# Four buffers of one-hot rows, weights prepared inside their loop, and other divisions of work in the source pass and three gather passes

## The edit

Setup: the one-hot rows get four buffers (two more in the unused end of `rows`), and the weights are folded at tiles 64 to 84 of the loop on VectorE and TensorE. The node table holds the degree in place of its inverse root, copied by ScalarE; root and reciprocal are taken in `index` for the edges only. `src0`: the fourth tile of the stored first state goes from VectorE to GpSimd, and the scaling of the second state from VectorE (three tiles) and GpSimd (one) to ScalarE, a turn later. `L1`: the bias is added by a product of one row on TensorE, and ScalarE copies the result out of PSUM, in place of an addition on VectorE. `T1`: TensorE waits for ScalarE's copy only ahead of the second product. `T2`: the stored half product is loaded up to four turns ahead (four buffers) in place of two.

```diff
         hTs = (hT, u2)
-        pre_in = (y0, x3b)
+        pre_in = (y0, x3b, xin, outb)
 
         ps = ctx.enter_context(nc.psum_tensor("ps", [P, 8, 512], F32))
...
-        pre_arrived = transfer("pre_arrived", T2=1)
+        pre_arrived = transfer("pre_arrived", RING, T2=1)
...
+            signal(n, "src0") for n in ("x1_made", "x1_most", "rs1", "x2_made", "h_biased", "off2"))
 
         same_made, ew_put, ws_turned, ws_taken, ws_max = (
             signal(n, "tgt0") for n in ("same_made", "ew_put", "ws_turned", "ws_taken", "ws_max"))
...
         put_back = hT[:].rearrange("p a k d -> p (a k d)")[:, 0:BINS]
-        hot = hb[:].rearrange("p a k d -> p (a k d)").bitcast(F16)
-        hot_bin = [[hot[:, (2 * b + j) * BINS:(2 * b + j + 1) * BINS] for j in range(2)] for b in range(2)]
-        hot_lane = [[hot[:, 4 * BINS + (3 * b + j) * P:4 * BINS + (3 * b + j + 1) * P] for j in range(3)] for b in range(2)]
+        HOT = 2 * BINS + 3 * P
+        hot = [t[:].rearrange("p a k d -> p (a k d)")[:, at:at + HOT].bitcast(F16) for t, at in ((hb, 0), (rows, 2 * BINS))]
+        hot = [h[:, b * HOT:(b + 1) * HOT] for h in hot for b in range(2)]
+        hot_bin = [[h[:, j * BINS:(j + 1) * BINS] for j in range(2)] for h in hot]
+        hot_lane = [[h[:, 2 * BINS + j * P:2 * BINS + (j + 1) * P] for j in range(3)] for h in hot]
         iotas = y3[:, 0].rearrange("p k d -> p (k d)").bitcast(F16)
...
                     if p == "T2":
-                        pre_added.wait(sp, p, g, back=2)
-                        sp.dma_start(flat(pre_in[g.b]), one(h_pre, g)).then_inc(pre_arrived.of(g), 16)
+                        pre_added.wait(sp, p, g, back=RING)
+                        sp.dma_start(flat(pre_in[g.r]), one(h_pre, g)).then_inc(pre_arrived.of(g), 16)
                     if p == "LU":
                         step.wait(sp, p, g, back=2, k=3)
                         sp.dma_start(gb_in[:, g.b], quad_of(state3, g)).then_inc(x3_in.of(g), 16)
 
                 def turn(g):
                     state_load(g.less(-3))
-                    more_load(g.less(-1))
+                    more_load(g.less(-3 if p == "T2" else -1))
                     g = g.less(LATE[p])
                     if not g.inside(QUADS):
...
                     oe_st.wait_all(sp, p)
...
 
 
             def src0_turn(g):
-                for signal_, g_, t, buf, tr in ((x1_made, g, state1, outb, out_st), (x2_made, g.less(1), state2, x3b, more_st),
+                for signal_, g_, t, buf, tr in ((x1_made, g, state1, outb, out_st), (x2_made, g.less(2), state2, x3b, more_st),
                                                 (x3_made, g.less(2), state3, x3, x3_st), (h_kept, g.less(4), state_h, hb, h_st)):
                     if g_.inside(QUADS):
                         signal_.wait(sp, "src0", g_)
-                        if signal_ is x2_made:
-                            x2_most.wait(sp, "src0", g_)
...
                 bn0.wait(pool, p, g, back=2)
                 if p == "src0":
+                    x1_most.wait(pool, p, g, back=2)
                     x1_made.wait(pool, p, g, back=2)
                 gp.tensor_tensor(y0[:, g.b], xin[:, g.b], all4(c0h[:, :]), ALU.add).then_inc(y0_made.sem, 1)
 
             def row_pass(p, n, meanwhile):
...
                     meanwhile(g)
-                    if p == "src0" and g1.inside(n):
-                        rs1.wait(pool, p, g1)
-                        more_st.wait(pool, p, g1, back=2)
-                        gp.tensor_scalar(x3b[:, g1.b, 3, :], y1[:, g1.b, 3, :], rs[:, 1, g1.b, 3:4], None, ALU.mult)\
-                            .then_inc(x2_made.sem, 1)
+                    if p == "src0" and g.inside(n):
+                        rs0.wait(pool, p, g)
+                        out_st.wait(pool, p, g, back=2)
+                        gp.tensor_scalar(outb[:, g.b, 3, :], y0[:, g.b, 3, :], mv[:, 0, g.b, 3, 0:1], rs[:, 0, g.b, 3:4],
+                                         ALU.subtract, ALU.mult).then_inc(x1_made.sem, 1)
                     if p == "nodes" and g2.inside(n):
 
                         x3_turned.wait(pool, p, g2, back=2)
...
 
             def one_hot(g):
-                if g.c >= 2:
-                    dve.wait_ge(counted, g.lin(1, -1))
+                if g.c >= RING:
+                    dve.wait_ge(counted, g.lin(1, 1 - RING))
                 c = bass.ds(g.lin(1), 1)
-                (bin_s, bin_d), (lane_s, lane_t, lane_l) = hot_bin[g.b], hot_lane[g.b]
+                (bin_s, bin_d), (lane_s, lane_t, lane_l) = hot_bin[g.r], hot_lane[g.r]
                 v.tensor_scalar(bin_s, iota_bin, a_src[:, c], None, ALU.is_equal)
                 i = v.tensor_scalar(lane_s, iota_lane, b_src[:, c], mask[:, c], ALU.is_equal, ALU.mult)
...
-
-
-            v.tensor_scalar(center[:, :], ident[:, :], 1.0, -1.0 / P, ALU.mult, ALU.add)
-            v.tensor_scalar(half_center[:, :], ident[:, :], 0.5, -0.5 / P, ALU.mult, ALU.add)
...
+            def weights_alone():
+                dve.wait_ge(loaded, 16 * LOADS)
...
+                dve.wait_ge(astep, 1)
+                link(v.scalar_tensor_tensor(sp_col[:, :], b1_col[:, :], 0.0, sp_col[:, :], ALU.max, ALU.add))
+                v.tensor_scalar(spb, ones[:, :], sp_col[:, :], None, ALU.mult)
+
+            def weights_turned():
+                dve.wait_ge(tstep, T_TURNED)
...
+
+            def weights_folded():
+                dve.wait_ge(tstep, T_FOLDED)
...
+
+            def weights_last():
+                dve.wait_ge(tstep, T_A1)
+                v.tensor_copy(A1[:, :], bank(6)[:, 0, :])
+
+            weights_at = {64: weights_alone, 68: weights_turned, 76: weights_folded, 84: weights_last}
+
+            def tile_turn(g):
+                if g.c in weights_at:
+                    weights_at[g.c]()
+                one_hot(g)
+
+            run_turns(TILES, 0, tile_turn)
+
+            dve.wait_ge(tstep, T_COUNTED)
+            dve.wait_ge(codes_in, 16)
+            v.tensor_tensor(flat(x3)[:, 0:512], ps[:, 4, :], put_back[:, 0:512], ALU.add)
+            link(v.tensor_tensor(flat(x3)[:, 512:BINS], ps[:, 5, 0:BINS - 512], put_back[:, 512:BINS], ALU.add))
             for lo, n, bk in ((0, 512, 0), (512, BINS - 512, 1)):
-                v.tensor_copy(table[:, lo:lo + n, 1], ps[:, 4 + bk, 0:n])
-                v.tensor_scalar(flat(x3)[:, lo:lo + n], ps[:, bk, 0:n], 1.0, None, ALU.max)
-                link(v.tensor_scalar(flat(x3b)[:, lo:lo + n], ps[:, bk, 0:n], 1.0, None, ALU.min))
-                link(v.scalar_tensor_tensor(table[:, lo:lo + n, 0], ps[:, 2 + bk, 0:n], float(P), table[:, lo:lo + n, 1],
-                                            ALU.mult, ALU.add))
-            v.drain().then_inc(roots_in, 1)
-            dve.wait_ge(astep, 2)
-            link(v.reciprocal(flat(x3)[:, 0:BINS], flat(x3)[:, 0:BINS]))
-            dve.wait_ge(codes_in, 16)
-            v.tensor_tensor(table[:, :, 0], table[:, :, 0], put_back, ALU.add)
-            link(v.tensor_tensor(table[:, :, 1], flat(x3)[:, 0:BINS], flat(x3b)[:, 0:BINS], ALU.mult))
+                v.scalar_tensor_tensor(table[:, lo:lo + n, 0], ps[:, 2 + bk, 0:n], float(P), flat(x3)[:, lo:lo + n],
+                                       ALU.mult, ALU.add)
             v.drain().then_inc(vstep, 1)
             leave(dve)
 
...
                         pre_arrived.wait(dve, p, g)
                         h_turned.wait(dve, p, g, back=2)
-                        v.tensor_tensor(flat(hTs[g.b]), ps[:, 6:8, :].rearrange("p n c -> p (n c)"), flat(pre_in[g.b]), ALU.add)\
+                        v.tensor_tensor(flat(hTs[g.b]), ps[:, 6:8, :].rearrange("p n c -> p (n c)"), flat(pre_in[g.r]), ALU.add)\
                             .then_inc(pre_added.sem, 1)
                     if p == "tgt0" and g1.inside(QUADS):
...
 
-                        own, near = SELF[g.b], NEIGH[g.b]
+                        near = NEIGH[g.b]
                         product.wait(dve, p, g)
-                        stepped(v.tensor_tensor(y3[:, 0], bank(own), all4(b1c[:, :]), ALU.add), g, 1)
+                        own_kept.wait(dve, p, g)
                         out_made.wait(dve, p, g, back=2)
                         for k in range(4):
                             c = 4 * g.c + k
-                            i = v.scalar_tensor_tensor(y1[:, g.b, k, :], bank(near)[:, k, :], winv[:, c:c + 1], y3[:, 0, k, :],
+                            i = v.scalar_tensor_tensor(y1[:, g.b, k, :], bank(near)[:, k, :], winv[:, c:c + 1], y3[:, g.b, k, :],
                                                        ALU.mult, ALU.add)
-                        stepped(i, g, 2)
+                        stepped(i, g, 1)
                         moments(g)
                     elif p == "L2":
 
...
+                        if not nodes:
+                            x1_made.wait(dve, p, g, back=2)
                         aggregate(0, g.b, mv0)
                     if i5:
                         rs3.wait(dve, p, g5)
...
```

(163 more changed lines are left out.)

13 lines of the change are left out of this document (1 added, 12 removed).

## The program it belongs to

```python
edge_index = jnp.stack([src, dst])
# L0: segment sums of 160 edge attributes, softplus MLP
x = _layernorm(x + _L0_gnn_ref(x, edge_attr3_10x16, edge_index, W1, b1, W2, b2))
# L1: weighted mean of source rows; (x @ Wself.T + bs + h_neigh @ Wneigh.T + bn) / 2
x = _layernorm(x + _L1_gnn_ref(x, edge_weight, src, dst, ...))
# L2: relu(x @ w_s + segment_sum((x @ w_n)[src], dst))
x = _layernorm(x + _L2_gnn_ref(x, w_s, w_n, src, dst))
# L3: two Chebyshev convolutions (K = 3, 128 -> 256 -> 128), four Laplacian products
x = _layernorm(x + _L3_gnn_ref(x, edge_index, W1, b1, W2, b2))

# in L3: degrees by source, without self loops
deg = jax.ops.segment_sum(jnp.where(src != dst, 1.0, 0.0), src, num_segments=n)
dis = jnp.where(deg > 0, deg ** (-0.5), 0.0)
w = jnp.where(src != dst, -dis[src] * dis[dst], 0.0)
```

## The kernel as it stood

| what | value |
|---|---|
| median of 3 runs | 4299.2 us |
| the profiled execution: its own time, and its span | 4299.13 us, 4297.3 us |
| busy in the span: PE, DVE, ACT, POOL | 3239.8, 3126.4, 2440.3, 3174.9 us |
| one-hot loop: from one group of three tiles to the next, by the timeline (219.23 - 215.97) | 3.26 us |
| last one-hot ends; reciprocal of 782 columns; store of the node table issued; first copy of `tgt0` | 241.98; 5.04 long; 260.06; 263.44 us |
| `T1`: a turn, by the chain of waits (3028.10 - 3022.78) | 5.32 us |
| `L1`: two turns, by the chain (2550.86 - 2540.53) | 10.33 us |
| `src0`, window 702 to 756 us, 54 us: ACT, POOL busy | 40.17, 38.63 us |
| `src0`, window 700 to 900 us: ACT idle before its root (`sd<-mv`, L1120), released by DVE | 56.3 us |
| `T2`, window 3380 to 3480 us: DVE's add (L893) waits for the load `x3b<-h_pre` | 33.2 us in 10 waits |

### Profiler output for the unedited kernel

The page is one execution under the profiler, slowest core; times in us unless marked ns, Lnnn a source line. Parts: engine busy times, 40 slices in busy tenths (PEclk is TensorE's granted clock), DMA queues, the critical chain, the costliest instruction groups (busy, mean ns, idle before and its releaser), DMA issues. The chain is left out here.

```text
span 4297.3 us, 74901 instructions
## 1 busy us (share of the span) xinstructions
PE 3239.8 (75%) x20670; PEld 2550.4 (59%) x20670; DVE 3126.4 (73%) x13028; ACT 2440.3 (57%) x7163; POOL 3174.9 (74%) x3630
## 2 busy tenths in 40 slices
PE   5668966667999999999999566576998989921111
PEld 2235545556888888888888466564555769811111
DVE  6779979997888888888888588785223446655554
ACT  0027757776888888888888566113665754411111
POOL 6637767775888888888888575776756757677777
PEclk9989979999999999999999788898999999955555
DMA  0036635553222222222222244454777978733332
GB/s 23 5 99 188 188 107 198 192 194 114 75 76 80 75 76 79 75 77 79 75 75 80 82 156 138 145 158 160 250 237 248 306 255 264 255 114 96 97 95 73
DMA packets 311878, 575.84 MB, mean 134 GB/s; under 512 B 69502, under 2 KB 97975, under 8 KB 311466
## 3 DMA queue, kind: packets, MB, share of 16 engines
q1 hardware_dynamic: 235178, 443.56, 30.2%
q0 software_dynamic: 76288, 127.51, 10.7%
HBM read 301.23 MB, written 271.14 MB: 133 GB/s over the span
## 5 line engine op out<-in xcount | busy, mean ns | idle before, releaser
L561 POOL DMA_INDIRECT rows<-state,rows_of_src x588 | 555.8, 945 | 250.9 <-issue 171.3
L1356 PE MATMUL ps<-ident,rows 128*128 128x128 f32 x1372 | 280.0, 309 | 577.8 <-ACT rows L1132 501.9
L1132 ACT ACTIVATE rows<-rows,lap_w 128x128 f32<-128x128 f32 (+1 forms) x784 | 270.6, 419 | 605.1 <-DMA rows<-lap,rows_of_lap 468.9
L843 DVE TENSOR_TENSOR_SCAN x<-same,x,ps 128x512 f32<-128x512 uint8 x336 | 428.9, 1277 | 238.4 <-PE ps L1356 204.3
L1356 PEld LDWEIGHTS ps<-ident,rows 128*128 128x128 f32 x1372 | 191.1, 159 | 639.8 <-ACT rows L1132 455.7
L561 POOL DMA_INDIRECT rows<-lap,rows_of_lap x392 | 392.9, 1002 | 167.3 <-issue 117.0
L1115 ACT ACTIVATE yTa<-ps 128x512 f32<-128x512 f32 x392 | 232.3, 592 | 457.6 <-PE ps L1338 453.2
L644 POOL DMA_INDIRECT lk<-node_table,look_idx x392 | 388.3, 991 | 91.4 <-issue 78.1
L1494 PE MATMUL ps<-V,hT 128*128 128x128 f32 x3136 | 402.7, 282 | 5.7 <-ACT hT L1245 5.7
L959 DVE BATCH_NORM_STATS2 bn<-y 128x6 f32<-128x128 f32 x1764 | 378.7, 276 | 23.3 <-POOL y L596 23.2
L619 POOL TENSOR_SCALAR x<-u,negm,rs 128x128 f32<-128x128 f32 x784 | 339.6, 442 | 74.5 <-DVE rs L992 73.6
(11 more groups left out here) (259 smaller groups left out, 9148.9 us busy)
## 6 DMA issues: line engine op xcount, KB each, us to landing
state_h<-hb SPq DMA_DIRECT2D x98, 512.0 KB, 4.6
xin<-in_x_dram SPq DMA_DIRECT2D x196, 256.0 KB
out_dram<-outb SPq DMA_DIRECT2D x196, 256.0 KB, 2.1
xe<-state SPq DMA_DIRECT2D x147, 256.0 KB
state<-outb SPq DMA_DIRECT2D x98, 256.0 KB, 2.1
state<-oe SPq DMA_DIRECT2D x98, 256.0 KB, 2.1
h_pre<-hb SPq DMA_DIRECT2D x49, 512.0 KB, 3.1
rows<-in_edge_attr_10x_dram SPq DMA_DIRECT2D x48, 320.0 KB, 3.2
```

The source lines that it names most:

```text
L561: gp.indirect_dma_start(out=dest[:, at, k, 0:width], out_offset=None, in_=table_, in_offset=bass.IndirectOffsetOnAxis(ap=index[:, c:c + 1] ...
L843: v.tensor_tensor_scan(t[0:np_, g.b].rearrange("p k d -> p (k d)"), same[0:np_, 512 * g.c:512 * g.c + 512], ps[0:np_, bk + g.b, :], t[0:np ...
L1356: i = t.transpose(bank(g.b)[:, k, :], rows[:, g.r, k, 0:P], ident[:, :])
```

## Timing with the edit

Run time went up by 2.8%.

The changed kernel takes 4416.56 us (median of 8 runs, 4410.58 to 4425.45) against 4298.7 us before: 1.0275 times the time, 95% interval 1.0264 to 1.0286, so 118 us slower, where 109 us faster had been forecast. The profiled execution has a span of 4407.3 us.

The account below looks back on a forecast made before the run. Stages closed by a barrier each pass their gain to the end: 53 - 2 (index root) + 29 + 12 + 15 + 6 = 113 us, rounded down for seams to 109, giving 4190 us, 8 times in 10 between 4163 and 4222.

Parts of the forecast that it names:

- One-hot loop and setup, 53 us: Setup: four buffers remove VectorE's 0.71 us wait per three tiles; the table's store starts near 207 us, 53 us saved.
- Source pass, 29 us: Source pass: VectorE bounds it at about 8.2 us a turn; relieved, 7.6 us a turn, 29 us saved over 49.
- The feared growth by 2.3 us a turn: Source pass: ScalarE's four scalings delay the root VectorE waits for, each turn growing 2.3 us, 113 us more.
- First gather pass, 12 us saved: First gather pass: 5.2 us a turn, mostly VectorE's; VectorE loses 0.67 us, gathers allow 4.9 us, 12 us saved.
- Third gather pass, 15 us: Third gather pass: TensorE's 7.2 us wait in 20 turns for ScalarE's copy hides behind a product, 15 us saved.
- Fourth gather pass, 6 us: Fourth gather pass: waits for the stored half product go, but gathers and a busy DMA stand close behind; 6 us saved.
- The way to a slower kernel: Source pass: scalings ahead of ScalarE's root, other passes giving nothing, about 4360 us; slower given chance 0.02.

## Review

### Why the prediction was wrong

The kernel became 118 us slower (4298.7 to 4416.6 us) where 109 us faster, 4190 us, was forecast. The main cause: in the first gather pass the bias is added by a product that uses one row of TensorE's array. With these products in the stream the granted clock stayed near half (0.53 in place of 0.86), though TensorE was 92% busy, and the products around them started further apart at either clock. A turn of the pass took 9.97 us in place of 5.0, the pass 493 us in place of 274. With the same products over all 128 rows, and nothing else changed, the clock was 1.00, the pass took 284 us and the kernel 4208.1 us (0.9785 of the time before, interval 0.9769 to 0.9802). With the pass put back as it was the kernel took 4195.4 us; with that pass's change alone in the old kernel, 4518.8 us; and with one-row products put into the second gather pass instead, that pass went from 262 to 485 us and the kernel to 4412.9 us.

How much of it is the clock can be estimated. A turn has four groups of three products. With one-row products a group took 1.06 us start to start in the few us at the full clock and 1.87 us at the low clock; with 128 rows it took 0.67 us at the full clock. The turn over 128 rows took 5.3 us, so one-row products at the full clock would make it about 5.3 + 4 x 0.39 = 6.9 us. Of the 4.7 us between the two turns about 1.6 are then the slower pace and 3.1 the clock. By this estimate the pass would have taken 284 + 49 x 1.6 = 362 us even at the full clock, some 90 us longer than before.

Point by point:

- **One-hot loop and setup, 53 us: right, a little small.** It was said that four buffers take away VectorE's wait of 0.71 us per three tiles, and that the table's store starts near 207 us. The group went from 3.26 to 2.57 us, the store to 201.8 us, the stage lost 58 us. GpSimd's scatters did become the next limit, as said: they end at 195.4 us, and read-back and table took 6.4 us from there to the store, where about 9.5 had been allowed.
- **Source pass, 29 us: right in size, the limit misnamed.** The forecast took ScalarE for the next limit, at 7.6 us a turn, with GpSimd at about 7.1. The stage lost 31.5 us. From 700 to 800 us ScalarE is busy 94.73 of 100 us and VectorE 95.39, but the chain of waits runs through GpSimd: its gathers, its addition and its new scaling are 59% of it, 30% is time with no visible wait, and ScalarE's root is 0.6%. The feared growth by 2.3 us a turn did not come.
- **First gather pass, 12 us saved: wrong, and the step that failed.** The forecast wrote "VectorE loses 0.67 us, TensorE gains four small matmuls". The four got no price and no reason for having none; what they do to the clock and to the pace of the other products was not asked. They cost 217 us in this pass, which took 276 us without them and all else kept; over 128 rows they would have cost 8 us. The step failed a second time, by less: it took VectorE's 86% busy for the limit and 5.2 us for a turn, read from two turns of the chain. Over all 49 turns the gathers took 244.4 us, 5.0 a turn, and from 2500 to 2604 us they waited 1.8 us for anything but their own issue: GpSimd paced the pass, and there were no 12 us to save. With the bias product left out altogether and ScalarE's copy kept, the gathers took 244.9 us and the pass 276 us, 3 us more than before, although VectorE had 0.67 us a turn less.
- **Third gather pass, 15 us: right.** TensorE's wait of 7.2 us in 20 turns for ScalarE's copy is hidden behind the first product; the pass lost 16.0 us.
- **Fourth gather pass, 6 us: right.** Loading the stored half product earlier saved 5.9 us; from 3400 to 3500 us the gathers keep GpSimd busy 75.6 us in 100, as in the passes that they limit.
- **The way to a slower kernel** was sought in the source pass's root, with 4360 us. The real one was in the first gather pass, where the change put products of a new shape on TensorE.

Without the first gather pass the terms add up to 101 us, and 103 us were measured with that pass put back (4298.8 to 4195.4 us).

The slow pass starts at half clock, as before. At that clock TensorE's products and transposes of a turn fill about 9.2 of 9.97 us, so it hardly idles; this brought the clock up only for a few us in every 48 or so. More work is not what it lacked: in the old pass TensorE was busy 5.21 us in the ten from 2430 us, at 0.50, and 7.51 us in the next ten, at 0.92. With the bias product over 128 rows the clock was 0.85 in the ten us from 2352 us, with the first turn of products in them and TensorE busy 8.45 us.

The Trainium skill, "TensorE: Matmul & The Clock Gate", Part 1, says that activity releases the throttle and lists the 2.4 GHz level as that of the busy state. The trace does not bear this out for busy time as the profile counts it: 92% busy at a mean of 0.53, so mostly at 1.2 GHz. The same page's section on LDWEIGHTS says that a load's time goes by its columns and not by its contraction rows, and its table under "Why this matters for your kernels" that a 32-row product takes as long as a 128-row one. The trace agrees on the loads: those of one product took 0.50 us for 32 rows and for 128. It does not bear out the second in this stream: a group of three products took 1.87 us start to start at the low clock with a product of 1 or 32 rows in it, and 1.28 us with one of 128.

What stays open: whether it is the unfilled rows themselves that the clock follows, or the slower pace, seen at the low clock as stalls of 0.22 us before the weight loads beside such a product; and why the pace is slower. Products over one and over 32 rows have both, those over 128 rows neither. No run was made between 32 and 128 rows.

### What to carry to other kernels

Before a product with few contraction rows goes into a stream of TensorE work, price it by the pace of the stream and by the clock too: replacing one bias row by 128 alike rows against the identity kept the number and width of the products and here decided 208 us (4416.6 to 4208.1 us). Read the granted clock of the stage, not only TensorE's busy share: high busy share at a low clock is the mark of this trap. And taking work from the busiest engine shortens a loop only if that engine paces it. Here VectorE was busy 86 us in 100, but GpSimd's gathers, busy 76 with a gap of 0.30 us after each, set the turn of 5.0 us.

### What the runs showed of the hardware

The granted clock stayed at its lower level for nearly the whole of a pass of 490 us with TensorE 92% busy. And a product of 1 or 32 rows among products of 128 rows slowed the stream at either clock: a group of three took 1.06 in place of 0.67 us at the full clock, 1.87 in place of 1.28 us at the low one. Few rows do not always keep the clock down. In the first stage (`tgt0`) of the changed kernel, products of 33 rows and of one row make up 26.0 of 113.1 us of summed matmul time from 300 to 400 us (23%), and the clock is 0.97; in the slow pass the one-row products are 28.3 of 99.0 us (29%). The groups of `tgt0`, the products with few rows and one with 128:

```profile
L1413 PE MATMUL ps<-x3b,W1Tb 33*128 33x512 f32 x34 | 19.1, 642 | 0.0
L1412 PE MATMUL ps<-x,W1Ta 128*128 128x512 f32 x34 | 18.9, 639 | 8.1 <-DVE x3b L858 8.0
...
L1417 PE MATMUL ps<-ident,x3b 1*128 1x1 f32 x68 | 6.9, 201 | 0.0
```

The rows with values in them don't explain it by themselves either: the 128-row form multiplies by the identity, which has 128 values that are not zero, as many as the one row of ones, and the form with 32 rows of ones has 4,096 and is slow.
